# GpSimd's indirect transfers without waits for the landing of the chunk before, in four graph layers

## What was changed

GpSimd no longer waits for the landing of the chunk issued just before. The waits for the data and for the buffers stay: `sd_in`, `hid_ready`, `est`, `gat[c]` of the group before in layer 1, `u_ready` and `look_taken`, and those of the other engines for `gat` and `sc`.

```diff
-RESTS = (2, 4)
...
                     pool.wait_ge(est[c], (g + 1) * 16)
                     pool.nop(nofuse=True)
-                    if c in RESTS:
-                        pool.wait_ge(gat[c - 1], (g + 1) * 16 * CT)
-                        pool.nop(nofuse=True)
                     for t in range(c * CT, (c + 1) * CT):
...
                     if behind:
                         pool.wait_ge(gat[c], g * (16 * CT))
-                        pool.nop(nofuse=True)
-                    if c:
-                        pool.wait_ge(gat[c - 1], (g + 1) * 16 * CT)
                         pool.nop(nofuse=True)
                     for t in range(c * CT, (c + 1) * CT):
...
                     if gated:
                         pool.wait_ge(look_taken, g * NCH + c + 1)
                     pool.nop(nofuse=True)
-                    if c in RESTS:
-                        pool.wait_ge(sc[c - 1], (g + 1) * 16 * CT)
-                        pool.nop(nofuse=True)
                     for t in range(c * CT, (c + 1) * CT):
```

## The program it belongs to

```python
# layer 0
h = relu(concat([x[dst], x[src], edge_attr_32], 1) @ W1 + b1)
x = layernorm(x + segment_sum(h @ W2 + b2, dst, N))
# layer 1
msg = x[src] * rsqrt(max(out_deg, 1))[src][:, None]
x = layernorm(x + relu(where(in_deg > 0, segment_sum(msg, dst, N) * cj, x) @ W.T + b))
# layer 2
msg = (dis[src] * dis[dst])[:, None] * x[dst]
x = layernorm(x + relu(segment_sum(msg, src, N) @ W.T + b))
# layer 3
gate = silu(edge_attr_40 @ W1.T + b1) @ W2.T + b2 + adapt_logit(type[src], type[dst])
msg = gate * x[dst] * (cutoff(distance) * mult[dst])[:, None]
agg = segment_sum(msg, src, N) / segment_sum(mult[dst], src, N)
x = layernorm(x + layernorm(x + agg) * gamma + beta)
```

## The kernel as it stood

| what | us |
|---|---|
| median of 3 runs (18046.67 to 18073.42) | 18066.97 |
| the profiled execution, its time and its span | 18105.4, 18103.6 |
| POOL busy | 11114.4 (61%) |
| PE, DVE, ACT busy | 11626.4 (64%), 8768.7 (48%), 3863.2 (21%) |
| L1767, 6250 scatters in layers 2 and 3: busy, idle before | 6087.7, 3095.4 |
| L551, 3125 gathers in layer 0: busy, idle before | 3015.8, 1656.0 |
| L1093, 1875 gathers in layer 1: busy, idle before | 1822.6, 1631.0 |
| DVE L628 (layer 0), idle before that a gather ended | 1103.5 |
| granted PE clock: 200 to 4700, 5000 to 8000, 8400 to 9400, 14500 to 17000 us | 1.00, 0.66, 0.50, 0.50 |

### Profiler output for the unedited kernel

One profiled execution on the slowest core, in us unless ns is written; L12 is line 12 of the kernel. 1 busy time (PEld: TensorE's weight loads), 2 busy tenths in 40 slices (PEclk: granted clock), 3 DMA queues, 4 the chain that ended last, 5 costly groups with the idle time before them and its releaser, 6 DMA issues. The chain is left out here.

```text
span 18103.6 us, 291623 instructions
## 1 busy us (share of the span) xinstructions
PE 11626.4 (64%) x64352; PEld 9579.1 (53%) x64353; DVE 8768.7 (48%) x19588; ACT 3863.2 (21%) x10408; POOL 11114.4 (61%) x11400
## 2 busy tenths in 40 slices
PE   6777777777666666666777666656754445555556
PEld 6666666666544444444555555555633235555555
DVE  4666666666677666664112444444332234344444
ACT  1111010111222222223443111111032223333331
POOL 4666666666545555555666666666356666666663
PEclk9999999999866666665555555555555555555555
DMA  5444444444211111113333222222233333333331
GB/s 122 88 89 88 88 89 89 90 89 89 60 42 43 45 43 45 45 44 82 110 111 106 78 77 78 77 78 78 57 86 91 86 86 82 81 82 82 82 82 49
DMA packets 1579142, 1406.93 MB, mean 78 GB/s; under 512 B 987004, under 2 KB 1445903, under 8 KB 1574658
## 3 DMA queue, kind: packets, MB, share of 16 engines
q1 hardware_dynamic: 601532, 636.68, 13.8%
q0 software_dynamic: 410000, 462.80, 10.9%
q10 hardware_dynamic: 567508, 306.27, 6.1%
HBM read 984.49 MB, written 420.17 MB: 78 GB/s over the span
## 5 line engine op out<-in xcount | busy, mean ns | idle before, releaser
L1767 POOL DMA_INDIRECT order<-l_msg,l_uring x6250 | 6087.7, 974 | 3095.4 <-issue 1711.3
L551 POOL DMA_INDIRECT l_rows<-btab,l_sd x3125 | 3015.8, 965 | 1656.0 <-issue 1045.2
L1916 PEld LDWEIGHTS ps<-l_ordb,l_ohs 128*128 128x128 f32 x15040 | 3263.6, 331 | 313.8 <-issue 313.8
L1916 PE MATMUL ps<-l_ordb,l_ohs 128*128 128x49 f32 x15040 | 3385.2, 415 | 0.0
L1093 POOL DMA_INDIRECT l_rows<-y,l_sd x1875 | 1822.6, 972 | 1631.0 <-DMA l_rows<-y,l_sd 586.1
L1914 PE MATMUL ps<-l_none 1*128 1x490 bf16 x752 | 437.8, 582 | 2391.6 <-DVE l_ohs L1799 1179.1
L692 PE MATMUL ps<-l_rhs,l_lhs 64*128 x6250 | 1421.9, 423 | 791.1 <-DVE l_rows L628 480.6
L692 PEld LDWEIGHTS ps<-l_rhs,l_lhs 64*128 64x128 f32 x6250 | 1350.8, 328 | 852.3 <-issue 852.3
L1914 PEld LDWEIGHTS ps<-l_none 1*128 1x128 bf16 x752 | 73.9, 98 | 2481.5 <-issue 1265.8
L707 PEld LDWEIGHTS ps<-l_ohe,l_hid 128*128 128x128 f32 x6250 | 1344.9, 332 | 38.0 <-ACT l_hid L737 18.8
L707 PE MATMUL ps<-l_ohe,l_hid 128*128 128x32 f32 x6250 | 1362.8, 402 | 3.0 <-ACT l_hid L737 3.0
(11 more groups left out here) (317 smaller groups left out, 16061.3 us busy)
## 6 DMA issues: line engine op xcount, KB each, us to landing
l_ordb<-order SPq DMA_DIRECT2D x752, 250.0 KB
l_dstb<-ids SPq DMA_DIRECT2D x250, 600.0 KB
order<-l_msg,l_uring POOLq DMA_INDIRECT x6250
order<-l_zero ACTq DMA_DIRECT2D x125, 775.0 KB
l_eat<-in_ea40P SPq DMA_DIRECT2D x625, 120.0 KB, 2.1
gates<-l_made ACTq DMA_DIRECT2D x625, 120.0 KB
l_gin<-gates SPq DMA_DIRECT2D x125, 600.0 KB
l_rows<-btab,l_sd POOLq DMA_INDIRECT x3125
```

Of the source, the lines that this page charges most:

```text
L551: pool.indirect_dma_start(rows[:, t, :], None, d["btab"], bass.IndirectOffsetOnAxis(ap=sd[:, t, 0:1], axis=0)).then_inc(gat[c], 16)
L1767: pool.indirect_dma_start(d["order"], bass.IndirectOffsetOnAxis(ap=uring[:, t:t + 1], axis=0), msg[:, t, :], None).then_inc(sc[c], 16)
L1916: done = t.matmul(red[b % 2][:, ds(slots[k], MW)], ohs[b][:, k, :], ordb[b][:, k, 0:MW], start=False, stop=False, skip_group_check=True)
```

## Measured

The edit saved 7.0% of the run time.

The changed kernel takes 16805.74 us (median of 4 runs, 16791.52 to 16810.33), the kernel before 18061.18 us beside it. The ratio is 0.9304 with a 95% interval of 0.9288 to 0.9320: 1255 us less, of the 1565 us that the sum allowed at most.

What follows compares the result with a forecast made beforehand. GpSimd was taken to set the pace in layers 0, 2 and 3. Savings of 535 and 1030 us, 1565 us at most, less 145 us left 1420 us, so 16650 us was predicted, range 16450 to 17300 us.

Steps and rivals of the forecast that it cites:

- the sum: Layers 0, 2 and 3: removed waits save 535 us plus 1030 us, together 1565 us at most.
- full price: Layers 0, 2, 3: each removed wait saves its idle time less 0.30 us, 2.14 or 2.06 us.
- The step by which transfers keep their price: Layers 0, 2, 3: transfers don't get slower without waits; a gather still takes 0.96 us after fifteen in a row.
- The way to slower: Layers 0, 2, 3: the queue backs up, each issue lengthens; 1.20 us per transfer ends near 18660 us; slower had chance 0.13.
- The sizes of a wait: 2.14 us for 250 waits in layer 0, 2.06 us for 500 waits in layers 2 and 3.
- Layer 1: GpSimd waits there for the next ids, which TensorE releases, so removing two waits per group gains 0.
- the discount: Some 10%, 145 us, off for groups where GpSimd meets the next limit, above all layer 2's first 40.

Runs made afterwards that it cites:

- narrow gates: The changed kernel with the gate jobs of layers 2 and 3 made for 128 of 384 columns and 2 of 5 tiles, same loads and stores: 16428.47 us.

## Looking back

### Why the prediction was right, and which of its terms was off

**Main cause.** GpSimd issues one indirect transfer after the other in layer 0 and in most of layers 2 and 3 and sets the pace there, so its waits for landings lengthened these layers by their full price. Taking the waits out of layer 0 shortened it from 4500.8 to 3950.3 us, 551 us for 250 waits or 2.20 us each. In groups 40 to 124 of layers 2 and 3 it was 692 us for 340 waits, 2.04 us each. With the waits put back in the groups of layers 2 and 3 that have fewer than two gate jobs the kernel took 17517 us, 711 us more than the changed kernel. With four waits per group in layer 0 in place of none it took 18138 us, at least 1317 us more than kernels without them, so nothing of the 500 waits hid.

**The step by which transfers keep their price held.** The prediction argued that after fifteen gathers in a row one still took 0.96 us, so that the queue wouldn't fill. After the change GpSimd issues hundreds in a row and the mean is 958 ns, 965 before; a scatter has 971 ns, 974 before. The way to slower never began.

**The sizes of a wait were right to a few per cent where they stood.** The prediction took 2.14 us in layer 0 and 2.06 us in layers 2 and 3, the idle time less the 0.30 us ahead of any issue. The page DMA: Bandwidth & Descriptors of the Trainium skill (section Anatomy of one DMA — SWDGE (gpsimd) path) puts the fixed part of such a transfer at about 2.0 us, most of it the receipt from the memory written; these waits, 2.36 and 2.44 us from the end of the last issue, are near that. A wait is not the same everywhere, though: put ahead of chunk 1 (a chunk is five transfers) of layer 0 it stood 4.3 us, for a cause that no run isolates.

**Layer 1 was rightly given nothing.** The prediction held that GpSimd waits there for ids in any case. GpSimd's wait for the next ids grew from 581.8 to 1087.9 us and swallowed the 586.1 us of landings. With the waits put back in layer 1 alone layer 1 took 3439.6 us, against 3434.1 us without them on the same chip.

**The term that was mis-sized is the discount.** The prediction took off 145 us for groups in which GpSimd meets the next limit; the traces show 265 us less than full price in the first 40 groups of layers 2 and 3. It named the place (TensorE at half clock, 0.50 granted, making gates) but treated GpSimd as almost the pace there. It wasn't at all. In layer 2's first 40 groups the period is 37.9 us before and 37.8 us after; the waits for landings only ran while GpSimd would have stood for ScalarE. With the 98 waits put back in the groups of layers 2 and 3 that are followed by two gate jobs, the layers took 4217.5 and 4186.1 us, against 4217.4 and 4186.2 without them. What sets the pace of these groups is a path without GpSimd: the gate jobs, in which TensorE and ScalarE hand ten items to each other (some 27 us of the 37.8), and the loads and the look-up of the next group. With the gate work cut to about a third and the traffic left alone, a group fell from 38.3 to 31.8 us without waits, and in layer 2's first 40 groups the waits were then worth 150 us, not 5.

**The groups with one gate job have the same limit.** Groups 9 to 39 of layer 3 got half the price, 62 of 128 us. Before, they took 36.3 us each, and GpSimd was the pace: ScalarE waited 323.3 us for landings of scatters between 13800 and 14650 us. Without the waits GpSimd alone would need 36.3 - 3.73 = 32.6 us (an estimate: the two waits stood 4.33 us together, 3.73 us above the usual gaps). They took 34.3 us, and between 12900 and 13700 us ScalarE waited for no landing: the path through gate job, loads and look-up is the longer one by then. With the narrow gates, and no waits, they took 32.9 us.

By the two traces the 1565 us of the sum thus lose 265 us in those groups and 8 us in the later ones, and gain 16 us in layer 0 and 10 us in layer 1: 1318 us. What is left to the timed 1255 us is mostly the kernel before, whose trace is from a set of runs with a median of 18110 us and not of the 18061 us beside the result. On the chip of that set the kernel with the 98 waits, which cost nothing, took 1297 us less than the kernel before. Of the 156 us by which the kernel came out slower than the forecast, 120 us are this term; the range was wide enough for it.

### What to carry over

A wait of the engine that sets the pace is worth its idle time less what stands there anyway; the same wait on an engine that another gate stops a little later is worth nothing, and the profile puts both down to the landing in the same words. Look at each stretch by the period of its repeating unit, before you multiply the number of waits by a mean: if the engine meets even a few other releasers in that stretch (here 91.3 us of waiting for ScalarE in 40 groups), it is near the next limit, and its own waits may be all slack. The surer sign is on the other side: look whether any engine waits for what this one delivers. In layer 2's first 40 groups of the kernel before ScalarE waited for no scatter to land, so nothing hung on GpSimd there, and the trace said so ahead of the change.

### What the runs showed that I had not expected

**VectorE lengthens single transfers of GpSimd.** In layer 3's first 40 groups two operations of VectorE on 1200 elements, each with both inputs in SBUF, meet a scatter (changed kernel, VectorE and GpSimd, the other engines left out):

```profile
13068.57 1.41 DVE L1831 TENSOR_TENSOR l_gate<-l_gin,l_cwg 128x1200 f32<-128x1200 f32 x1 [0.28 <-issue]
...
13069.19 1.63 POOL L1757 DMA_INDIRECT order<-l_msg,l_uring  x1 [0.30 <-issue]
...
13070.09 1.41 DVE L1834 TENSOR_TENSOR l_gate<-l_gate,l_cwa 128x1200 f32<-128x1200 f32 x1
...
13071.53 0.41 DVE L1841 TENSOR_TENSOR l_msg<-ps,l_gate 128x245 f32<-128x245 f32 x1
...
13072.71 0.96 POOL L1757 DMA_INDIRECT order<-l_msg,l_uring  x1 [1.89 <-issue]
```

The scatter takes 1.63 us in place of 0.97. In these 40 groups no scatter that ran clear of the two operations took more than 1.04 us, and those that met them took up to 2.03 us. The page SBUF — State Buffer of the Trainium skill (section Who interferes with whom) says that a tensor_tensor with both inputs in SBUF contends with GpSimd's reads, and this trace agrees for scatters, which read their row numbers from SBUF; the same section reports a probe in which a tensor_tensor stalled no DMA, and for these transfers the measurement differs. The mechanism itself is inferred: no run took VectorE's part away.

**The gap behind it is a wait for VectorE's result, which the profile calls issue.** The transfer that starts 1.89 us behind is the first of the next group, and it may only scatter messages that VectorE has multiplied: the operation at 13071.53, which ends at 13071.94, 0.77 us ahead of it. It is the same 0.77 us in all of groups 9 to 39, and also where the wait is long and the profile names VectorE, as in group 9:

```profile
12729.97 0.41 DVE L1841 TENSOR_TENSOR l_msg<-ps,l_gate 128x245 f32<-128x245 f32 x1
...
12731.15 0.97 POOL L1757 DMA_INDIRECT order<-l_msg,l_uring  x1 [14.38 <-DVE l_msg L1841]
```

Where the two operations fall into the middle of a group, with narrow gates and no waits, scatters are lengthened and the gap behind them stays 0.30 us:

```profile
12783.24 1.73 POOL L1758 DMA_INDIRECT order<-l_msg,l_uring  x1 [0.30 <-issue]
12785.27 1.21 POOL L1758 DMA_INDIRECT order<-l_msg,l_uring  x1 [0.30 <-issue]
```

There GpSimd is the pace and the longer scatters cost about 0.9 us a group (32.9 us against 32.0 us in the later groups). In the changed kernel no cost of theirs is seen, since GpSimd waits for VectorE behind them. VectorE in turn stood for the cut-off weights of ScalarE, these for the loads, and SyncE, which issues the loads in order, for the gate job of TensorE (changed kernel, 12900 to 13700 us; SPq is SyncE's queue):

```profile
DVE l_cwg L1814 <- ACT l_cut L1988: 266.8, 23, 11.9
...
ACT l_under L1982 <- DMA l_gin<-gates: 237.2, 23, 10.6
...
SPq L1714 <- PE ps L1913: 388.6, 119, 9.2
```

Another surprise is the landing ahead of chunk 1 in layer 0: 4.3 us against 2.4 to 2.6 us elsewhere in the group.
